# Four buffers of gathered rows, paired gathers and reordered up products in the last layer's experts

### Which function is being tuned?

```python
E, K, I = (16, 4, 176)
IS = 352
CAP = 128
...
xg = xpad[buf]                    # the 128 rows of each expert
gact = jax.nn.silu(jnp.einsum('ech,ehi->eci', xg, w_gate))
mid = gact * jnp.einsum('ech,ehi->eci', xg, w_up)
eout = jnp.einsum('eci,eih->ech', mid, w_down) * wbuf[..., None]
y = jnp.zeros((T + 1, h), x.dtype).at[buf.reshape(-1)].add(eout.reshape(-1, h))[:T]
shared = jax.nn.silu(x @ sw_gate) * (x @ sw_up) @ sw_down
return (y + shared).reshape(b, s, h)
```

### What does the change do?

`xg` has four slots instead of two, with a semaphore each. GpSimd issues four gathers at first, then after every odd expert's scatter the next two, in place of one gather ahead of each scatter. On TensorE, the turning and the up products of expert e+1 stand ahead of the look-up of e+4 and the down product of e, and the `LATE` block stands behind the down product instead of ahead of it. ScalarE and VectorE follow this order; on VectorE `name_rows` now stands ahead of `take`, and the late gate behind both.

```diff
--- before.py
+++ after.py
@@ -1997,6 +1997,7 @@
 SLOT = 6
 TOKENS = BATCH * T
 EARLY = 2
+XG = 4
 LATE = {0: (2, 3), 2: (3, 0), 4: (3, 1), 6: (3, 2), 8: (3, 3)}
 
 
@@ -2053,7 +2054,7 @@
         row, row2, w_slot = sb("row", [P, M_E]), sb("row2", [P, M_E]), sb("w_slot", [P, M_E, 1])
         rows = sb("rows", [P, M_E, 1], mybir.dt.uint32)
         w_e, w_ed = sb("w_e", [P, 2, CK, 2, M_C * P]), sb("w_ed", [P, 2, M_C, C])
-        xg, xgT = sb("xg", [P, 2, C]), sb("xgT", [P, 2, CK, P])
+        xg, xgT = sb("xg", [P, XG, C]), sb("xgT", [P, 2, CK, P])
         act_e, hid_e = sb("act_e", [P, 2, M_C * P]), sb("hid_e", [P, 2, M_C * P])
         out_e = sb("out_e", [P, 2, C])
         both = kept.wide[:].rearrange("p (b t c) -> p b t c", t=NT, c=C)
@@ -2081,7 +2082,7 @@
         w_in = [sem(f"e_w_in{s}") for s in range(2)]
         o_in, x2_in = kept.o_in, [sem(f"x2_in{s}") for s in range(2)]
         x3_stored = sem("x3_stored")
-        gathered = [sem(f"e_gathered{s}") for s in range(2)]
+        gathered = [sem(f"e_gathered{s}") for s in range(XG)]
         carrier_pool, carrier_dve = sem("carrier_pool"), sem("carrier_dve")
 
         o_b = d["o"].rearrange("(b t p) c -> b p t c", p=P, t=NT)
@@ -2226,9 +2227,9 @@
                 last.then_inc(looked, 1)
 
             def turn_rows(e):
-                s = e % 2
+                s = e % XG
                 pe.wait_ge(xgT_ready, e)
-                pe.wait_ge(gathered[s], 16 * (e // 2) + 16)
+                pe.wait_ge(gathered[s], 16 * (e // XG) + 16)
                 for k in range(CK):
                     last = nc.tensor.transpose(TB[0][:, k * P:(k + 1) * P], xg[:, s, k * P:(k + 1) * P], ident[:])
                 last.then_inc(xg_turned, 1)
@@ -2289,24 +2290,23 @@
                 if b + 2 < BATCH:
                     project(b + 2)
             hide(EARLY, 2)
-            look_up(0)
-            look_up(1)
-            look_up(2)
-            look_up(3)
+            for e in range(4):
+                look_up(e)
             turn_rows(0)
+            hide_rows(0)
             for e in range(M_E):
-                hide_rows(e)
                 if e + 1 < M_E:
                     turn_rows(e + 1)
+                    hide_rows(e + 1)
+                if e + 4 < M_E:
+                    look_up(e + 4)
+                down_rows(e)
                 if e in LATE:
                     b, j = LATE[e]
                     if j < M_CS:
                         hide(b, j)
                     else:
                         down_late(b)
-                if e + 4 < M_E:
-                    look_up(e + 4)
-                down_rows(e)
 
         @block.scalar
         def _(act):
@@ -2368,10 +2368,11 @@
                     project(b + 2)
             silu(EARLY, 2)
             keep_rows(0)
+            silu_rows(0)
             for e in range(M_E):
-                silu_rows(e)
                 if e + 1 < M_E:
                     keep_rows(e + 1)
+                    silu_rows(e + 1)
                 if e in LATE:
                     b, j = LATE[e]
                     if j < M_CS:
@@ -2428,9 +2429,9 @@
             pool.wait_ge(loaded, LOADED)
 
             def gather(e):
-                s = e % 2
-                if e >= 2:
-                    pool.wait_ge(xg_turned, e - 1)
+                s = e % XG
+                if e >= XG:
+                    pool.wait_ge(xg_turned, e - XG + 1)
                 pool.wait_ge(row_ready, e // 2 + 1)
                 pool.sem_inc(carrier_pool)
                 nc.gpsimd.indirect_dma_start(xg[:, s, :], None, d["x3"], bass.IndirectOffsetOnAxis(ap=rows[:, e, :], axis=0)).then_inc(gathered[s], 16)
@@ -2443,12 +2444,13 @@
                 nc.gpsimd.indirect_dma_start(d["y"], bass.IndirectOffsetOnAxis(ap=rows[:, e, :], axis=0), out_e[:, e % 2, :], None,
                                              compute_op=ALU.add).then_inc(scattered, 16)
 
-            gather(0)
-            gather(1)
+            for e in range(XG):
+                gather(e)
             for e in range(M_E):
-                if e + 2 < M_E:
-                    gather(e + 2)
                 scatter(e)
+                if e % 2 and e + 3 < M_E:
+                    gather(e + 3)
+                    gather(e + 4)
             for b in range(BATCH):
                 pool.wait_ge(f_var, b + 1)
                 nc.gpsimd.tensor_tensor(f_rms[:, b, :], f_rms[:, b, :], mhalf[:], ALU.pow).then_inc(f_rstd, 1)
@@ -2639,15 +2641,17 @@
             take(3)
             name_rows(1)
             take(4)
+            gate_rows(0)
             for e in range(M_E):
-                gate_rows(e)
+                if e + 1 < M_E:
+                    gate_rows(e + 1)
+                scale_rows(e)
+                if e % 2 and e // 2 + 2 < M_E // 2:
+                    name_rows(e // 2 + 2)
+                if e + 5 < M_E:
+                    take(e + 5)
                 if e in LATE and LATE[e][1] < M_CS:
                     gate(*LATE[e])
-                scale_rows(e)
-                if e + 5 < M_E:
-                    take(e + 5)
-                if e % 2 and e // 2 + 2 < M_E // 2:
-                    name_rows(e // 2 + 2)
             for b in range(BATCH):
                 measure(b)
                 if b:
```

### What does the profiler show before the change?

The page is one execution under the profiler, slowest core; times in us unless marked ns, Lnnn a source line. Parts: engine busy times, 40 slices in busy tenths (PEclk is TensorE's granted clock), DMA queues, the critical chain, the costliest instruction groups (busy, mean ns, idle before and its releaser), DMA issues. The chain is left out here.

```text
span 1822.0 us, 27598 instructions
## 1 busy us (share of the span) xinstructions
PE 1488.5 (82%) x10524; PEld 1004.0 (55%) x10524; DVE 1058.4 (58%) x2370; ACT 661.9 (36%) x1308; POOL 644.2 (35%) x1037
## 2 busy tenths in 40 slices
PE   5787787787869997867699899999999986787782
PEld 3353554544436664433467666676666776555661
DVE  4756556556223544468577777777777752255552
ACT  3062161351423221554254454544545432132112
POOL 3020020110000000012686667876778664110443
PEclk8999899899898998989799999999999986698897
DMA  2000000100002201251213442234422323321355
GB/s 57 1 1 1 24 2 1 47 2 1 13 16 67 74 24 37 79 123 42 60 24 64 82 82 42 53 70 82 82 44 51 65 47 70 113 81 47 92 124 137
DMA packets 222421, 96.63 MB, mean 53 GB/s; under 512 B 165833, under 2 KB 210930, under 8 KB 222290
## 3 DMA queue, kind: packets, MB, share of 16 engines
q1 hardware_dynamic: 216914, 82.29, 19.3%
q0 software_dynamic: 5376, 12.59, 2.8%
HBM read 63.15 MB, written 31.69 MB: 52 GB/s over the span
## 5 line engine op out<-in xcount | busy, mean ns | idle before, releaser
L1822 DVE SCALAR_TENSOR_TENSOR carried_x<-d_prep,k_cw,carried_x 128x511 f32<-128x511 f32 (+2 forms) x288 | 214.6, 746 | 23.6 <-ACT carried_x L1672 16.7
L1798 POOL TENSOR_TENSOR d_blk<-d_blk,k_small 64x30 f32<-64x30 f32 (+4 forms) x360 | 201.2, 559 | 28.2
L1476 PE MATMUL d_prep<-k_hT,k_w 128*128 128x512 f32 x384 | 189.1, 616 | 15.6 <-DVE carried_x L1822 5.2
L1794 POOL TENSOR_TENSOR k_small<-d_blk 64x30 f32<-64x30 f32 (+4 forms) x360 | 191.9, 533 | 27.3
L439 ACT ACTIVATE a_probs<-a_acc 128x896 f32<-128x896 f32 x128 | 117.1, 918 | 173.7 <-PE a_acc L264 107.9
L538 DVE TENSOR_REDUCE a_top<-a_turn 128x4 f32<-128x512 f32 (+3 forms) x240 | 147.7, 652 | 49.0 <-PE a_turn L226 40.4
L1507 PE MATMUL d_prep<-d_kq 128*128 128x256 f32 x384 | 103.1, 408 | 48.1 <-DVE d_AT L1865 25.8
L486 POOL TENSOR_TENSOR a_rstd<-a_rstd,a_mhalf 128x4 f32<-128x4 f32 x4 | 4.1, 1027 | 366.8 <-DVE a_rstd L590 366.8
L1507 PEld LDWEIGHTS d_prep<-d_kq 128*128 128x128 f32 x384 | 68.7, 196 | 84.2 <-DVE d_AT L1865 38.4
L1672 ACT ACTIVATE carried_x<-d_prep,k_cw 128x512 f32<-128x512 f32 x96 | 66.0, 687 | 125.5 <-PE d_prep L1476 125.2
L1476 PEld LDWEIGHTS d_prep<-k_hT,k_w 128*128 128x128 f32 x384 | 68.3, 197 | 76.9 <-issue 52.8
(11 more groups left out here) (352 smaller groups left out, 3355.2 us busy)
## 6 DMA issues: line engine op xcount, KB each, us to landing
d_alpha<-mid_alpha SPq DMA_DIRECT2D x48, 256.0 KB, 4.2
mid_x<-carried_x POOLq DMA_DIRECT2D x8, 512.0 KB, 3.4
carried_x<-mid_x SPq DMA_DIRECT2D x8, 512.0 KB, 3.9
mid_gate<-p_gate SPq DMA_DIRECT2D x4, 768.0 KB, 3.4
mid_v<-k_wide SPq DMA_DIRECT2D x4, 768.0 KB, 3.6
d_v_h<-mid_v SPq DMA_DIRECT2D x12, 256.0 KB, 6.7
d_gate_h<-mid_gate SPq DMA_DIRECT2D x12, 256.0 KB, 5.3
mid_a_blk<-d_AT SPq DMA_DIRECT2D x48, 64.0 KB, 2.5
```

The costliest lines, as they stand in the source:

```text
L1476: last = nc.tensor.matmul(PB[f % 2][:], w[:, n % 2, i, k, :], hT[:, k, b * T:(b + 1) * T], start=k == 0, stop=k == CK - 1)
L1794: nc.gpsimd.tensor_tensor(pr, blk[:, 0:t, t:t + 1].broadcast_to([lanes, t, m]), blk[:, t:t + 1, t + 1:BLK].broadcast_to([lanes, t, m]), AL ...
L1798: nc.gpsimd.tensor_tensor(blk[:, 0:t, t + 1:BLK], blk[:, 0:t, t + 1:BLK], pr, ALU.subtract).then_inc(subst, 1)
L1822: ins = nc.vector.scalar_tensor_tensor(dst, PB[f % 2][:, 0:T - j], cw[:, n % 2, f % 2, TAPS - 1 - j:TAPS - j], dst, ALU.mult, ALU.add)
```

### How long did it take before?

| what | us |
| --- | --- |
| median of 3 runs (1825.85 to 1831.01) | 1827.52 |
| span of the profiled execution | 1822.0 |
| first gather starts | 1684.43 |
| scatters of experts 0, 1, 2, 3 start | 1703.16, 1709.10, 1716.43, 1722.33 |
| scatters of experts 8, 9, 10, 11 start | 1759.63, 1765.64, 1770.39, 1776.69 |
| scatters of experts 12, 13, 14, 15 start | 1781.34, 1785.94, 1790.73, 1795.23 |
| loads of the summed output start | 1799.07 |
| scales of experts 1 and 3 start | 1706.14, 1719.45 |

### What was expected?

The prediction took a TensorE, one-hot and gather loop as the bound during late blocks, then the chain of scatters from scatter 9. Sum: 1827.5 + 0.3 + 1.0 = 1828.8, rounded to 1828.5 us, range 1823.5 to 1834.

### Did it help?

The edit cost 0.84% of the run time.

| | before | after |
| --- | --- | --- |
| median, us | 1829.26 | 1845.38 |
| lowest and highest of 4 runs, us | 1825.85 to 1831.75 | 1840.47 to 1850.06 |
| ratio, 95% interval | 1 | 1.0084 (1.0063 to 1.0104) |
| first gather starts, us | 1684.43 | 1691.17 |
| loads of the summed output start, us | 1799.07 | 1819.88 |

The change costs 0.84%, where 1828.5 us and no change beyond 0.3% had been forecast. The time lies outside the range of 1823.5 to 1834.

A forecast was written before the change was run, and what follows sets the result against it.

The forecast's parts named there:

- the gather wait: TensorE's 2.03 us wait for a gather in the 13.3 us loop of two experts; the change was said to remove it.
- if nothing ate the gain: Case of a looser one-hot loop: 2.03 us saved in four loops, scatter 9 6 us earlier, 1821 us; chance faster 0.16.
- the late block's move takes away cover: Behind an odd down product: scale, row names and one-hot, before 3.55 us and hidden under gather wait and late block.
- 7.9 us from an even to an odd down product: Late block 3.44, late silu, exposed copy 1.1, up products 1.95, look-up and down product 1.4: 7.9 us.
- 5.2 us from an odd to an even down product: While late blocks run: 3.6 for scale, row names and one-hot, plus 1.6 for look-up and down product.
- VectorE's one-hot loop: Behind an odd down product, one-hot for the next look-up, after scale and row names, covered only by turning and up products.
- down product 1: Up products pulled ahead and exposed copies were to push this down product back about 3 us.
- down product 9: The down product ahead of scatter 9, forecast to come about 2.5 us later.
- the 1.86 us of slack: Scatter 9's earlier wait for scatter 8, so that it would start only about 0.3 us later.
- After that the chain is unchanged: Scatters after scatter 12, each waiting for the one before to land, keep their pace; before, six intervals took 29.6 us.
- 1 us for the pairs: Two gathers standing ahead of scatter 10 were to cost about 1 us more by scatter 12.

### Why was the prediction wrong?

**The main cause.** The change makes the kernel 0.84% slower (1845.4 us against 1829.3) because the next expert's up products now stand right behind a down product, and they wait for something that only this down product sets off: the load of the next down weights, which one semaphore counts together with the up weights. TensorE waited 18.6 us for these loads, about 2 us each, where there had been no such wait. Pulling the up products ahead, on top of the four buffers and paired gathers alone, took the kernel from 0.9958 to 1.0156 of the time before. With a semaphore of their own for the down weights these waits were gone, but the kernel stayed at 1.0063: a second wait stood behind them, 10.8 us for gathers that are issued behind the scatter of an odd expert. With the first gather of each pair ahead of that scatter as well, the kernel came to 1.0023, from the 1.0084 of the whole change.

**Right: the gather wait goes. That its price was met is partly luck.** The prediction said that if nothing ate the gain, the scatter of expert 9 would start 6 us earlier and the time would be 1821 us. Four buffers and paired gathers alone, in the old order, gave 1821.5 us, a ratio of 0.9958 (0.9941 to 0.9974). But there the scatter of expert 9 (scatter 9) started 10.3 us earlier, counted from the first gather (70.9 instead of 81.2 us), and the six intervals behind it took 30.9 us instead of 29.6. In the whole change the gather waits fell from 16.0 to 2.5 us.

**Right: the late block's move takes away cover.** The prediction said that one-hot and row names, 3.6 us, would no longer be hidden behind an odd down product, and that this would eat the gain. The late block moved behind the down product by itself, on top of the four buffers, took back 0.46%, the whole gain of the gathers (1827.7 us, ratio 1.0004). The prediction's 7.9 us from an even to an odd down product was measured as 7.8 in the whole change (1737.20 to 1745.01).

**Near: 5.2 us from an odd to an even down product.** This is the pace while late blocks run, and it was measured as 5.8 us. The prediction took VectorE's one-hot loop as the longest. The load of down weights was longer: issue 0.34, landing 1.95, up products 2.05, look-up and down product 1.35, with 0.1 between them. So two experts took 13.6 us, where 13.1 were forecast and 13.3 had been needed before. That load was in none of the rows it used, since before nothing waited for it. The code shows it: `experts` issues the down weights behind `e_downed`, and `hide_rows` waits for 64 counts, all four loads. Counted from the first gather, down product 1 ended 4.5 us later than before (forecast: about 3), down product 9 6.0 us later (forecast: 2.5), and scatter 9 started 4.3 us later (forecast: 0.3). That the scatter would be less late than its down product was right, with 1.7 us; the down product itself was later than forecast. Two slips in its sum are small beside this: 2.5 us less the 1.86 us of slack leaves 0.6 and not 0.3, and 1828.8 was rounded down to 1828.5.

**Wrong, and the step that failed: "After that the chain is unchanged".** The prediction let the scatters behind scatter 9 go on at their old pace, six intervals in 29.6 us plus 1 us for the pairs. They took 39.3 us. An expert's own loop ahead of them, down product to down product, had grown to 7.0 us on average, with a load of down weights in every turn, longer than the 4.6 us of a scatter waiting for the one before. Two thirds of the stage's loss, 9.7 of 14.1 us, are here. The prediction never worked out TensorE's pace without late blocks; it had no wait to fill it, so it took the scatters as the limit.

**The clock added to it.** In this tail the up products took 3.4 to 3.6 us in four of five experts and 2.05 in the other, with TensorE idle for 1.7 to 2.2 us ahead of each, and the granted clock was 0.80 over the stretch. A low clock alone does not make the tail long. With the gathers alone it was 0.82 (1760 to 1794), and there the scatters set the pace. With both waits shortened it was 0.80 from scatter 9 to scatter 15, and the six intervals took 31.4 us. How much of the 9.7 us is clock and how much is the wait itself was not measured apart; 1.6 us of 6.8 in the last loop is the difference of the two durations.

**What stays open.** With both waits short the kernel is still 0.23% slower than before and about 0.65% slower than with the gathers alone (1.0023 / 0.9958). The trace points to the copy of turned rows, now in front of the up products (10.6 us, 16 times), and to the late block's place; neither was undone in that kernel. Nor was the new order of row names and one-hot on VectorE tried by itself. It lets an odd scatter run beside a one-hot, 3.6 us instead of 1.6. The changed kernel's chain of waits holds no scatter between the first gather and scatter 14, so it is not what the whole change waits for. But once the down weights have their own semaphore, the chain runs through these scatters, and a part of the 10.8 us of gather waits may be theirs. Putting the gather ahead of the scatter removed both, so the two are not told apart.

### What carries over to other kernels?

When work of the next step is pulled ahead, count for each thing it waits for which event sets it off, and how far ahead of the use that event now lies: two buffers that were enough with the old order gave one step less of lead with the new one. Read the waits' targets in the code too, not only the waits that the trace shows, since a semaphore shared by two loads costs nothing until the later one comes late. The Trainium skill, "DMA: Bandwidth & Descriptors", section "Rules for kernel authors", says to issue a DMA early and wait on its semaphore late; here the new order did the reverse, and the landing of the weights, 1.8 to 2.8 us and mostly 1.9, came into the open. And when one wait is taken away and the time stays, look for the one that stood behind it before giving the cause up: here the two together gave back 0.6%, and the first alone nothing clear of its interval.

### What did the runs show of the hardware?

A scatter's issue on GpSimd takes 1.6 us by itself, 2.9 us when VectorE starts its one-hot (128x2048, two inputs, 2.28 us) 0.9 us before it, and 3.6 us when both start together. In the kernel with the gather ahead of the odd scatter it is the gather that is stretched, from 1.0 to 2.3 us, and the scatter takes 1.6 us. The Trainium skill, "GPSIMD Engine Reference", section "Specifications", says that GpSimd's SBUF interfaces are shared with VectorE, with contention for VectorE instructions that have two SBUF inputs; the traces agree, with up to 2.0 us per scatter. The prediction had no term for it.

An indirect gather landed 3.4 us after its issue in the kernel before (the median). Where a second gather followed at once, in the kernel with the semaphore of its own for the down weights, the first of the pair landed after 3.9 to 4.1 us four times and after 3.3 us once. With the paired gathers alone the six intervals behind scatter 9 grew by only 1.3 us.
